# The two bodies behind a run-time branch on TensorE change places

## The chip, the cores and the metric

The kernel runs on one core of one Trainium2 chip. The metric is device time in microseconds (us), the median of three runs. A program on this chip is five instruction streams, one for each engine: TensorE (PE, which appears twice, as matmuls PE and as weight loads PEld), VectorE (DVE), ScalarE (ACT), GpSimd (POOL) and SyncE (SP, which here only starts DMAs). The streams meet only through semaphores.

## The reference

The input `x` is (16, 128, 256) and the context `v` has the same shape. The first layer is a decaying running average over the 128 tokens of each sequence, with keys from a layer norm of `x`; the second is a gated feed-forward layer with ternary weights.

```python
x = x + wkv(time_decay, time_first, layernorm(x), ctx_2048)
#   wkv, per step t:  y = (e1*aa + e2*v) / (e1*bb + e2), then aa, bb decay and take in k_t, v_t
xf = layernorm(x)
g = einsum('th,ih->ti', xf, gate_w) * gate_s      # gate_w, up_w: (704, 256), values -1, 0, 1
u = einsum('th,ih->ti', xf, up_w) * up_s
out = einsum('ti,hi->th', silu(g) * u, down_w) * down_s
x = x + out
```

## The kernel before

The 16 sequences are cut into 8 units of two sequences (256 tokens), and two units make a group of 512 tokens for the feed-forward part. All of `x`, `v` and the weights is loaded once, in the first 26 us, by DMAs that SP starts one after the other.

For a unit u, ScalarE makes `ek`, the exponentials of the normalised tokens (line L336). TensorE transposes them into the PSUM bank `ps_a` (`e_T(u)`, L600) and the weighted context into `ps_b` (`p_T(u)`, L609). VectorE runs two scans over time (`scan_e`, L487, into `sbe`; `scan_p`, L498, into `sbp`), and forms denominator and numerator (`denom`, L512; `numer`, L522). ScalarE takes the reciprocal by logarithm and exponential (`rden`, L347 and L354), GpSimd multiplies and adds the residual (L258, L264, into `xc`). Then TensorE transposes the result for the second norm (`x1_T(u)`, L619), VectorE takes its statistics (`stats2`, L529), ScalarE normalises (`norm2`, L370, into `nt`), and TensorE transposes back (`n_T(u)`, L627). ScalarE and VectorE split this into a rounded high part `xh` (L381) and a remainder `xl` (L545, `low_n`).

The feed-forward part multiplies both halves with the weights: `gate(n)` and `up(n)` (L645) into `ps_f`, `down(n)` (L660) into `ps_d`, for n from 0 to 23 (four groups of six blocks of 128 rows of the hidden layer). It needs rounded copies of the weights, `wgu_r` and `wd_r`. These are exact only when the weights have nothing in their low 16 bits. So the kernel checks that on the chip: ScalarE sums the low halves of both weight tensors (`wcheck`, L392), VectorE turns the sums into zero or one (`wany`, L453), TensorE adds them over the partitions (`count`, L668 and L669), and VectorE writes the integer `flag` (L457). With ternary weights the flag is 0.

TensorE alone reads the flag (L695), and it alone branches (L696). Up to there its stream has units 0 and 1; all the rest, from `e_T(2)` on, is `rest_of_program(exact)`, which is written into the program twice: once with the rounded weights (`True`) and once with the full ones (`False`). Each has 360 matmuls and 360 weight loads, in the same order and with the same waits. The other four engines don't branch. Every engine works its own list in the order written; all these orders were written out by hand.

The last matmul of the program is followed on VectorE by `finish(3)` (L574), then by the last two output DMAs of SP (L218), whose landing SP awaits before the closing barrier of all engines (L52).

Of the kernel before, what the change touches and what calls it, by code (L numbers as in the profile page):

```python
# [50 lines left out]
def build(nc, x_tok, x_ch, v_tok, v_ch, w_gu, w_d, vecs, out_ch):  # L51
    with ExitStack() as ctx:  # L52
# [253 lines left out]
        def _(act):  # L306
# [87 lines left out]
            def whi(_):  # L394

                act.wait_ge(s_wd, 16)
                nc.scalar.activation(wd_r[:, :, :], wd[:, :, :], ACT.Copy).then_inc(s_wdr, 1)
# [193 lines left out]
        def _(pe):  # L591
            def e_T(u):
                pe.wait_ge(s_ek, u + 1)
                if u == 0:
                    pe.wait_ge(s_ident, 1)
                else:
                    pe.wait_ge(s_den, u)
                for c in range(CC):
                    for b in range(UB):
                        last = nc.tensor.transpose(ps_a[:, c * UB + b, :], ek[:, u * UB + b, c * P:(c + 1) * P], ident[:, :])  # L600
                last.then_inc(s_eT, 1)

            def p_T(u):
                pe.wait_ge(s_pk, u + 1)
                if u >= 1:
                    pe.wait_ge(s_num, u)
                for c in range(CC):
                    for b in range(UB):
                        last = nc.tensor.transpose(ps_b[:, c * UB + b, :], vt[:, u * UB + b, c * P:(c + 1) * P], ident[:, :])  # L609
                last.then_inc(s_pT, 1)  # L610

            def x1_T(u):
                pe.wait_ge(s_x1, u + 1)
                if u >= 2:
                    pe.wait_ge(s_xl, u if u > 2 else 1)
                for b in range(UB):
                    for c in range(CC):
                        t0 = u * UT + b * T
                        last = nc.tensor.transpose(x1_bank(u)[:, b * C + c * P:b * C + (c + 1) * P], xc[:, c, t0:t0 + T],  # L619
                                                   ident[:, :])  # L620
                last.then_inc(s_x1T, 1)

            def n_T(u):
                pe.wait_ge(s_nt, u + 1)
                for b in range(UB):
                    for c in range(CC):
                        last = nc.tensor.transpose(x1_bank(u)[:, c * UT + b * T:c * UT + (b + 1) * T],  # L627
                                                   nt[:, u % 2, b, c * P:(c + 1) * P], ident[:, :])
                last.then_inc(s_nT, 1)

            def product(n, part, exact):

                g, m = divmod(n, MC)
                i = slot(n, part)
                if m == 0 and part == 0:
                    pe.wait_ge(s_xl, GU * (g + 1))
                if n == 0 and part == 0:
                    pe.wait_ge(s_wgur, 4)
                wait_slot_free(pe, i)
                tile = (m, FULL + m)[part] if m < FULL else 2 * FULL  # L640
                for c in range(CC):
                    for x in (xh, xl):
                        w, a = (wgu_r[:, c, tile, :], x[:, g % 2, c, :]) if exact else (
                            wgu[:, c, tile, :], x[:, g % 2, c, :].bitcast(F32))
                        last = nc.tensor.matmul(ps_f[:, i % RING, :], w, a, start=c == 0 and x is xh,  # L645
                                                stop=c == CC - 1 and x is xl)
                last.then_inc((s_gate, s_up)[part], 1)

            def down_(n, exact):
                g, m = divmod(n, MC)  # L650
                if n == 0:
                    pe.wait_ge(s_wdr, 1)
                if m == 0 and g >= 1:
                    pe.wait_ge(s_fin, CC * g)
                wait_low(pe, n)
                acts = (hh[:, m, :], hl[:, m, :]) if m < FULL else (hx[:, :],)
                for c in range(CC):
                    for i, a in enumerate(acts):
                        cs = slice(c * P, (c + 1) * P)
                        last = nc.tensor.matmul(ps_d[:, c, :], wd_r[:, m, cs] if exact else wd[:, m, cs],  # L660
                                                a if exact else a.bitcast(F32),
                                                start=m == 0 and i == 0, stop=m == MC - 1 and i == len(acts) - 1)
                    last.then_inc(s_dn, 1)
# [7 lines left out]
            def rest_of_program(exact):  # L671
                def gate(n):
                    product(n, 0, exact)

                def up(n):
                    product(n, 1, exact)

                def down(n):
                    down_(n, exact)

                e_T(2); x1_T(0); x1_T(1); p_T(2); e_T(3); n_T(0); n_T(1); p_T(3); e_T(4); x1_T(2); gate(0); gate(1)
                up(0); up(1); gate(2); n_T(2); gate(3); up(2); up(3); x1_T(3); down(0); gate(4); e_T(5); down(1)
                gate(5); up(4); n_T(3); down(2); e_T(6); x1_T(4); down(3); gate(6); up(6); gate(7); up(7); n_T(4)
                gate(8); gate(9); down(4); x1_T(5); up(8); down(5); up(9); gate(10); up(10); n_T(5); down(6); e_T(7)
                gate(11); down(7); gate(12); x1_T(6); gate(13); down(8); up(12); down(9); up(13); down(10); gate(14)
                n_T(6); down(11); gate(15); up(14); x1_T(7); up(15); down(12); gate(16); down(13); up(16); down(14)
                n_T(7); gate(17); down(15); gate(18); down(16); up(18); down(17); gate(19); up(19); gate(20); up(20)
                gate(21); down(18); gate(22); up(21); up(22); down(19); gate(23); down(20); down(21); down(22)
                down(23)
# [3 lines left out]
            pe.wait_ge(s_wd, 16)  # L693
            pe.wait_ge(s_flag, 1)
            found = pe.value_load(flag[0:1, 0:1], min_val=0, max_val=2 * P)  # L695
            with pe.If(found < 1):  # L696
                rest_of_program(True)
            with pe.Else():
                rest_of_program(False)
            pe.nop()  # L700


# [40 lines left out]
```

## Time and profile before

| | us |
|---|---|
| median of 3 runs | 110.58 (110.14 to 111.43) |
| the profiled execution's own time | 110.58 |
| its span, first to last instruction | 108.70 |
| TensorE busy with matmuls | 83.9 |
| ScalarE busy | 83.7 |
| VectorE busy | 80.8 |
| GpSimd busy | 66.4 |

The span is that of the instructions in the trace; 1.88 us of the profiled execution's time lie around it. Three engines are busy for three quarters of the span, so the chain that sets the end goes from one to the other: 36% of it is TensorE, 23% ScalarE, 13% GpSimd.

### The profile page before, as it was taken

How to read it: one execution, taken by the hardware profiler on the slowest of the kernel's cores; microseconds unless marked ns; L12 is line 12 of the kernel's file. 1: busy time of each engine (PE TensorE's matmuls, PEld its weight loads, DVE VectorE, ACT ScalarE, POOL GpSimd, SP SyncE). 2: the span in 40 equal slices, each digit the busy share in tenths (PEclk: the TensorE clock that was granted, in tenths of full speed). 3: DMA queues.
4: the chain of work that ended last, by engine and by line, in shares of the span. 5: the costliest groups of instructions: out<-in, count | busy, mean ns of one | idle time of the engine just before them, and what ended most of it. 6: DMA issues, size and time to landing. Idle time of an engine off the chain costs nothing.

```text
span 108.7 us, 1464 instructions
## 1 busy us (share of the span) xinstructions
PE 83.9 (77%) x380; PEld 64.7 (59%) x380; DVE 80.8 (74%) x169; ACT 83.7 (77%) x157; POOL 66.4 (61%) x100
## 2 busy tenths in 40 slices
PE   0016530549499999987999999999999999999930
PEld 0013320526396877755888768777777777877710
DVE  1726999699989999978999999896772457505460
ACT  4274899989989998999999899999965844464400
POOL 2025965898743598896596658984997603373500
PEclk9999999999999999999999999999999999999996
DMA  2999999995000000000000050000050000500005
GB/s 49 282 334 401 388 366 366 372 380 210 3 0 0 6 3 0 0 0 0 0 0 0 0 193 0 6 3 0 0 193 3 0 0 12 187 0 0 0 21 184
DMA packets 6458, 10.77 MB, mean 99 GB/s; under 512 B 560, under 2 KB 3632, under 8 KB 6320
## 3 DMA queue, kind: packets, MB, share of 16 engines
q1 hardware_dynamic: 6304, 10.62, 27.5%
q8 instruction: 5, 0.08, 0.3%
q10 hardware_dynamic: 144, 0.03, 0.2%
q14 instruction: 5, 0.04, 0.1%
HBM read 8.55 MB, written 2.10 MB: 98 GB/s over the span
## 4 chain that ended last, share of the span: by engine, by line
PE 36%; ACT 23%; POOL 13%; DMA 8%; issue 8%; DVE 6%; SPq 1%; DVEq 1%; POOLq 0%; ACTq 0%
PE ps_f L645 21%; PE ps_d L660 10%; DMA wgu<-w_gu 8%; POOL hl L294 4%; POOL yk L258 4%; ACT L308 4%; ACT rden L354 3%; ACT ek L336 3%; ACT junk L392 3%; ACT rden L347 2%; POOL xc L264 2%; PE ps_x L627 2%; ACT sil L406 2%; DVE sbe L487 2%; PE ps_a L600 2%
## 5 line engine op out<-in xcount | busy, mean ns | idle before, releaser
L645 PE MATMUL ps_f<-xh,wgu_r 128*128 128x512 f32 x88 | 35.7, 406 | 0.1
L645 PE MATMUL ps_f<-xl,wgu_r 128*128 128x512 f32 x88 | 34.8, 395 | 0.0
L294 POOL TENSOR_TENSOR hl<-h,hh 128x512 fp32r<-128x512 f32 x20 | 25.7, 1294 | 10.5 <-ACT hh L417 10.3
L559 DVE SCALAR_TENSOR_TENSOR h<-ps_f,vec,sil 128x512 f32<-128x512 f32 (+1 forms) x24 | 17.9, 747 | 10.5 <-PE ps_f L645 5.8
L645 PEld LDWEIGHTS ps_f<-xh,wgu_r 128*128 128x128 f32 x88 | 16.5, 188 | 4.8 <-ACT sil L406 0.6
L645 PEld LDWEIGHTS ps_f<-xl,wgu_r 128*128 128x128 f32 x88 | 16.6, 188 | 3.4
L600 PE MATMUL ps_a<-ident,ek 128*128 128x128 f32 x32 | 7.0, 359 | 12.8 <-ACT ek L336 11.9
L660 PE MATMUL ps_d<-hh,wd_r 128*128 128x512 f32 x40 | 16.5, 412 | 0.4 <-POOL hl L294 0.3
L406 ACT ACTIVATE sil<-ps_f,vec 128x512 f32<-128x512 f32 x20 | 13.5, 687 | 3.1 <-PE ps_f L645 2.9
L660 PE MATMUL ps_d<-hl,wd_r 128*128 128x512 f32 x40 | 15.8, 395 | 0.0
L417 ACT ACTIVATE hh<-h 128x512 fp32r<-128x512 f32 x20 | 12.3, 626 | 4.3 <-DVE h L559 4.0
L258 POOL TENSOR_TENSOR yk<-num,rden 128x508 f32<-128x508 f32 x8 | 10.2, 1274 | 6.7 <-DVE num L522 3.7
L600 PEld LDWEIGHTS ps_a<-ident,ek 128*128 128x128 f32 x32 | 5.2, 188 | 13.8 <-ACT ek L336 13.6
L487 DVE TENSOR_TENSOR_SCAN sbe<-decay,ps_a 128x512 f32<-128x512 f32 x8 | 9.7, 1215 | 3.8 <-PE ps_a L600 3.5
L308 ACT ACT_TABLE_LOAD x8 | 10.3, 1283 | 1.3 <-PEq L737 1.2
L336 ACT ACTIVATE ek<-xt,nb,rs 128x256 f32<-128x256 f32 x16 | 8.7, 590 | 2.7 <-POOL nb L236 2.7
L264 POOL TENSOR_TENSOR xc<-xc,yk 128x508 f32<-128x508 f32 x8 | 10.2, 1281 | 0.6
L498 DVE TENSOR_TENSOR_SCAN sbp<-decay,ps_b 128x512 f32<-128x512 f32 x8 | 9.7, 1210 | 0.5 <-issue 0.2
L660 PEld LDWEIGHTS ps_d<-hh,wd_r 128*128 128x128 f32 x40 | 7.5, 188 | 3.0 <-POOL hl L294 1.4
L660 PEld LDWEIGHTS ps_d<-hl,wd_r 128*128 128x128 f32 x40 | 7.5, 188 | 1.5
L370 ACT ACTIVATE nt<-ps_x,nb,rs 128x256 f32<-128x256 f32 x14 | 7.1, 556 | 1.4 <-POOL nb L280 1.3
L545 DVE TENSOR_TENSOR xl<-ps_x,xh 128x512 fp32r<-128x512 f32 x7 | 4.8, 686 | 3.8 <-ACT xh L381 3.8
(72 smaller groups left out, 134.4 us busy)
## 6 DMA issues: line engine op xcount, KB each, us to landing
xt<-x_tok SPq DMA_DIRECT2D x8, 256.0 KB, 9.0
xc<-x_ch SPq DMA_DIRECT2D x4, 512.0 KB, 10.1
out_ch<-xc SPq DMA_DIRECT2D x8, 256.0 KB, 2.5
wgu<-w_gu SPq DMA_DIRECT2D x1, 1408.0 KB, 8.9
vt<-v_tok SPq DMA_DIRECT2D x2, 512.0 KB, 9.0
vc<-v_ch SPq DMA_DIRECT2D x2, 512.0 KB, 9.1
wd<-w_d SPq DMA_DIRECT2D x1, 768.0 KB, 10.3
vec<-vecs ACTq DMA_DIRECT2D x1, 25.0 KB, 2.5
```

The source lines that it names most:

```text
L258: nc.gpsimd.tensor_tensor(yk[:, u % 2, :, 1:T], num[:, u % 2, :, 1:T], rden[:, u % 2, :, 1:T], ALU.mult).then_inc(s_y, 1)
L264: nc.gpsimd.tensor_tensor(later(xc, u), later(xc, u), yk[:, u % 2, :, 1:T].rearrange("p (c b) t -> p c b t", c=CC), ALU.add).then_inc(s_x1, 1)
L294: nc.gpsimd.tensor_tensor(hl[:, m, :], h[:, n % HS, :], hh[:, m, :].bitcast(F32), ALU.subtract).then_inc(s_hl, 1)
L308: nc.scalar.preload_act_table_set(name)
L336: last = nc.scalar.activation(ek[:, b, :], xt[:, b, :], ACT.Exp, scale=rs1[:, b:b + 1], bias=nb1[:, b:b + 1])
L406: nc.scalar.activation(sil[:, n % 2, :], f, ACT.Silu, scale=vec[:, V_GS + m:V_GS + m + 1]).then_inc(s_sil, 1)
L417: nc.scalar.activation(hh[:, m, :], h[:, n % HS, :], ACT.Copy).then_inc(s_hh, 1)
L487: nc.vector.tensor_tensor_scan(sbe[:, u % 2, :, :].rearrange("p q t -> p (q t)"), decay[:, :, :].rearrange("p q t -> p (q t)"), ps_a[:, :, ...
L559: nc.vector.scalar_tensor_tensor(h[r, n % HS, :], ps_f[r, slot(n, 1) % RING, :], vec[r, V_US + m:V_US + m + 1], sil[r, n % 2, :], ALU.mult ...
L600: last = nc.tensor.transpose(ps_a[:, c * UB + b, :], ek[:, u * UB + b, c * P:(c + 1) * P], ident[:, :])
L645: last = nc.tensor.matmul(ps_f[:, i % RING, :], w, a, start=c == 0 and x is xh, stop=c == CC - 1 and x is xl)
L660: last = nc.tensor.matmul(ps_d[:, c, :], wd_r[:, m, cs] if exact else wd[:, m, cs], a if exact else a.bitcast(F32), start=m == 0 and i == ...
```

## The change

The condition is turned round, and with it the order in which the two bodies stand. Before, the body with the rounded weights stood first and the branch went to the other when the flag was above 0. Now the body with the full weights stands first, and the one with the rounded weights stands behind it, as the other branch. The flag's value, and which of the bodies it selects, are as before: with these inputs the rounded one.

```diff
             found = pe.value_load(flag[0:1, 0:1], min_val=0, max_val=2 * P)
-            with pe.If(found < 1):
+            with pe.If(found > 0):
+                rest_of_program(False)
+            with pe.Else():
                 rest_of_program(True)
-            with pe.Else():
-                rest_of_program(False)
             pe.nop()
```

The streams of VectorE, ScalarE, GpSimd and SyncE are the same row for row. On TensorE the rows up to the branch are the same too. These are they in the changed program, from the count of the check on; the two rows of L600 behind the branch belong to the body that stands first.

```order
L668 MATMUL ps_d<-wany,ones 1x1 [waits s_wany,s_ones]
L669 MATMUL ps_d<-wany,ones 1x1
L695 TENSOR_LOAD flag [waits s_flag,s_wd,s_wgu]
L695 ISA x2
L696 COMPARE_AND_BRANCH
L600 MATMUL ps_a<-ident,ek 128x128 [waits s_den,s_ek]
L600 MATMUL ps_a<-ident,ek 128x128 x3
```

Nothing moved here but what the branch skips: the L600 behind it is now that of the full weights.

On TensorE between the two bodies, before (`wd_r` are the rounded weights, `wd` the full ones):

```order
L660 MATMUL ps_d<-hl,wd_r 128x512
L660 MATMUL ps_d<-hx,wd_r 128x512 [waits s_hx]
L660 MATMUL ps_d<-hx,wd_r 128x512
L696 UNCONDITIONAL_BRANCH
L600 MATMUL ps_a<-ident,ek 128x128 [waits s_den,s_ek]
```

and now:

```order
L660 MATMUL ps_d<-hl,wd 128x512
L660 MATMUL ps_d<-hx,wd 128x512 [waits s_hx]
L660 MATMUL ps_d<-hx,wd 128x512
L696 UNCONDITIONAL_BRANCH
L600 MATMUL ps_a<-ident,ek 128x128 [waits s_den,s_ek]
L600 MATMUL ps_a<-ident,ek 128x128 x3
```

The branch over the second body closed the executed body before; now it closes the one that isn't executed, and the L600 behind it is the first instruction of the executed one.

On TensorE at the program's end, before:

```order
L660 MATMUL ps_d<-hh,wd 128x512
L660 MATMUL ps_d<-hl,wd 128x512
L660 MATMUL ps_d<-hx,wd 128x512 [waits s_hx]
L660 MATMUL ps_d<-hx,wd 128x512
L698 UNCONDITIONAL_BRANCH
L52 UNCONDITIONAL_BRANCH
```

and now:

```order
L660 MATMUL ps_d<-hh,wd_r 128x512
L660 MATMUL ps_d<-hl,wd_r 128x512
L660 MATMUL ps_d<-hx,wd_r 128x512 [waits s_hx]
L660 MATMUL ps_d<-hx,wd_r 128x512
L698 UNCONDITIONAL_BRANCH
L52 UNCONDITIONAL_BRANCH
```

The executed body now runs up to the program's end, where the other stood.

## Rows read from the trace of the kernel before

**Rows 1.** The page: span, busy time by engine, and the instruction queue q8.

```profile
span 108.7 us, 1464 instructions
PE 83.9 (77%) x380; PEld 64.7 (59%) x380; DVE 80.8 (74%) x169; ACT 83.7 (77%) x157; POOL 66.4 (61%) x100
...
q8 instruction: 5, 0.08, 0.3%
```

**Rows 2.** TensorE's queue at L695, L696: durations ns min/median/max, first and last start us.

```profile
L695 PEldq TENSOR_LOAD <-flag x1: 492/492/492, 16.7 to 16.7; - x1
L696 PEldq COMPARE_BRANCH  x2: 86/1857/3628, 17.6 to 103.7; - x2
```

**Rows 3.** Timeline of TensorE: start us, us, what, idle before it and releaser.

```profile
15.91 0.19 PE L669 MATMUL ps_d<-wany,ones 128*1 128x1 f32 x2
20.28 1.12 PE L600 MATMUL ps_a<-ident,ek 128*128 128x128 f32 x4 [4.17 <-ACT ek L336]
21.18 1.06 PE L619 MATMUL ps_x<-ident,xc 128*128 128x128 f32 x4
23.83 1.12 PE L619 MATMUL ps_d<-ident,xc 128*128 128x128 f32 x4 [1.58 <-POOL xc L264]
...
29.55 1.12 PE L627 MATMUL ps_d<-ident,nt 128*128 128x128 f32 x4
...
31.90 0.60 PE L619 MATMUL ps_x<-ident,xc 128*128 128x128 f32 x4
32.26 0.49 PE L645 MATMUL ps_f<-xh,wgu_r 128*128 128x512 f32 x1
```

**Rows 4.** Timeline of VectorE, same columns.

```profile
21.50 1.22 DVE L487 TENSOR_TENSOR_SCAN sbe<-decay,ps_a 128x512 f32<-128x512 f32 x1 [0.88 <-PE ps_a L600]
...
26.28 1.22 DVE L498 TENSOR_TENSOR_SCAN sbp<-decay,ps_b 128x512 f32<-128x512 f32 x1 [0.19 <-PE ps_b L609]
...
31.33 0.69 DVE L545 TENSOR_TENSOR xl<-ps_d,xh 128x512 fp32r<-128x512 f32 x1 [0.15 <-ACT xh L381]
```

**Rows 5.** Timeline of ScalarE, same columns.

```profile
23.73 0.91 ACT L347 ACTIVATE rden<-den,elift 128x254 f32<-128x254 f32 x2 [0.35 <-DVE den L512]
...
28.48 1.02 ACT L370 ACTIVATE nt<-ps_d,nb,rs 128x256 f32<-128x256 f32 x2
```

**Rows 6.** Windows: stretch, length, busy us and (instructions) of PE, PEld, DVE, ACT, POOL; clock, DMA share, GB/s.

```profile
31.70:50.00 18.30, 17.43 (x88) 13.26 (x86) 17.01 (x33) 17.82 (x34) 13.34 (x20) 1.00 0.01 1
50.00:73.00 23.00, 22.62 (x105) 17.67 (x106) 22.14 (x43) 22.13 (x38) 16.55 (x26) 1.00 0.07 24
73.00:100.00 27.00, 26.87 (x121) 21.20 (x120) 14.47 (x24) 17.64 (x30) 15.20 (x16) 1.00 0.11 40
```

**Rows 7.** DMA, 103.6 to 107.3 us: busy tenths in 40 slices; queue: packets, MB, share.

```profile
DMA  0000000000800000000000004999899841699999
...
q8 instruction: 1, 0.02, 2.1%
```

**Rows 8.** DMA, 17.5 to 20.3 us.

```profile
DMA  9999999989989999999989999999999899999899
...
DMA packets 629, 1.06 MB, mean 380 GB/s; under 512 B 36, under 2 KB 183, under 8 KB 629
...
q1 hardware_dynamic: 629, 1.06, 106.4%
```

**Rows 9.** Closing line L52 (columns as rows 2), and the last output DMAs in SP's timeline.

```profile
L52 PEldq DRAIN x1: 68/68/68, 107.3 to 107.3; - x1
L52 SPq COMPARE_BRANCH x1: 33/33/33, 108.3 to 108.3; - x1
...
105.04 1.20 SPq L218 DMA_DIRECT2D out_ch<-xc  x2
```

**Rows 10.** DMA, 107.3 to 108.7 us.

```profile
DMA  9969350000200000000090000000000000000000
...
q8 instruction: 1, 0.02, 5.4%
```

**Rows 11.** Windows between the starts of TensorE's instruction packets (columns as rows 6).

```profile
0.00:37.20 37.20, 18.21 (x80) 14.00 (x81) 29.67 (x78) 29.79 (x66) 20.77 (x44) 1.00 0.66 230
37.20:68.00 30.80, 29.60 (x144) 22.83 (x143) 29.13 (x55) 29.69 (x53) 23.94 (x34) 1.00 0.05 18
68.00:90.20 22.20, 22.07 (x102) 17.18 (x101) 14.24 (x28) 17.29 (x29) 15.28 (x18) 1.00 0.07 24
```

## The prediction

> **What bounds the kernel now.** I read the page first, for the engines' shares, then the chain that ended last, then the timelines of the engines around the branch, because the diff touches nothing but that branch. The page shows three engines busy for 74 to 77% of the span [rows 1], so no one engine bounds the whole. But TensorE does from 31.7 us on: in the three stretches from there to 100 us it is busy for 17.43 + 22.62 + 26.87 = 66.92 of 68.30 us [rows 6]. Whatever sets the start of the first `gate` product, at 32.26 us [rows 3], therefore sets nearly everything behind it. The question is what lies between the branch, at 17.6 us [rows 2], and that product.
>
> Three things are to be seen there. First, after its two small matmuls of the check TensorE does nothing until `e_T(2)` at 20.28 us, an idle time of 4.17 us that ScalarE's `ek` ends [rows 3]. The branch sits inside this hole: it starts at 17.6 and took 86 ns [rows 2], so about 20.28 - 17.7 = 2.6 us of cover are left. Second, `e_T(2)` is awaited: VectorE stood idle for 0.88 us and started the scan of unit 2 the moment it came [rows 4]. Third, from 21.50 us VectorE, and from 23.73 us ScalarE, work without a gap of note up to what `gate(0)` needs: VectorE's only idle times over 0.1 us are 0.19 and 0.15, up to `xl` at 31.33 [rows 4], and ScalarE waits 0.35 us for `den` at 23.73 and then runs on to `nt` of unit 1, which ends at 29.50 [rows 5]. Both have unit 2's work written ahead of unit 1's norm, so a late `e_T(2)` delays `gate(0)`, although `gate(0)` doesn't use unit 2.
>
> **The change, part by part.** The instructions executed are the same ones, apart from the branches. The first body's 360 matmuls and 360 weight loads (380 of each are executed in all, 20 before the branch) [rows 1] now stand between the branch and its target. Three costs follow.
>
> *The branch at 17.6 us is now taken, across one body.* The trace has just such a jump: at the end, TensorE jumps from behind the rounded body over the full one, the same 720 instructions, and that is the second record of L696, at 103.7 us: 3.628 us, where the branch that was not taken cost 0.086 [rows 2]. What it waits for can be seen in the DMA view: one instruction packet of 16 KB on queue q8 starts at slice 10 of 40, about 104.6 us, and takes 2.1% of 16 engines' 3.7 us, 1.24 us; the jump is over at 107.3 [rows 7]. So the jump is 0.9 us to the packet, 1.25 us of packet, 1.4 us until the stream goes on. The three packets before it belong to running straight on: TensorE took 144 + 143 instructions from the first to the second and 102 + 101 from there to the third [rows 11], some 250 per packet. 720 instructions are nearly three packets, and three sequential packets had not brought the jump's target in at the end. The new jump is exactly as long, so I expect it to miss too.
>
> The price at the new place has two ends. Below: the same 3.63 us. The jump ends at 17.6 + 3.6 = 21.2, and `e_T(2)` starts then instead of at 20.28: 0.95 us late. Not below that, since I see no reason why the fetch should go faster at this place than on quiet DMA engines. Above: the DMA engines aren't quiet. At 104.6 us nothing else moved [rows 7]; from 17.5 to 20.3 us queue q1 alone keeps all 16 engines busy, 106.4% by packet times at 380 GB/s [rows 8], and no instruction packet was fetched under such a load anywhere in this trace. If the packet gets half of its engine, it takes 2.5 us for 1.25, and the jump 3.63 + 1.25 = 4.88. If all three parts double, 7.3 us, and `e_T(2)` is 17.6 + 7.3 - 20.28 = 4.6 us late. I take the middle between no load and half an engine, 4.25 us, because 2.4 of the 3.6 us are not the packet's transfer: the jump ends at 21.85 to 21.9, and `e_T(2)` starts at 21.9, 1.6 to 1.65 us late.
>
> The pages bear on this. The Trainium skill (DMA: Bandwidth & Descriptors, Queues, rings and completion order) says that each DMA engine goes round between the queues that have work, a packet at a time. By it the fetch waits for its turn and shares, but doesn't queue behind the whole backlog of q1; no run here shows it yet. By half an engine's share the time would be 112.8.
>
> *What the delay becomes.* VectorE's scan starts late by all of it; 0.19 us of idle at 26.28 may absorb a part on that engine, ScalarE's line none [rows 4, 5]. TensorE itself catches up (it waited 1.58 us at 23.83 [rows 3]), which doesn't help, since the two others carry the delay to `xl` and `nt`. Behind 32.26 us only 1.38 us in 68.3 are idle on TensorE [rows 6], and those gaps are waits for work that has moved with it. So of 1.65 us I let 0.05 go: +1.6 us.
>
> *The jump at the end goes.* 3.63 us less on TensorE's queue from 103.7 to 107.3. The cover is the last output: SP starts it from 105.04, and its landing lets SP on at 108.3, a full microsecond after TensorE's closing drain at 107.3 [rows 9]. So the span gains nothing, and would gain nothing if the jump were free. Around the span it could: TensorE fetches one more packet at slice 20 of 40, 108.0 us, for 5.4% of 16 engines' 1.4 us = 1.2 us, to 109.2, beyond the span's end [rows 10]. I put this at 0, with -1.88 us, all of what lies around the span, as its far end.
>
> Sum, against the profiled execution's own 110.58 us, which is also the median: 110.58 + 1.6 + 0 = **112.2 us**. (A run of this kernel tells about 1% from no change; the three runs before spread over 1.3 us.)
>
> **The rivals.**
>
> *The jump costs its idle price.* 17.6 + 3.63: `e_T(2)` is 0.95 late, less up to 0.2 absorbed: 111.3 to 111.5. For it: the packet is one of thousands. Against it: the engines are full.
>
> *The fetch is held up badly.* 4.6 us late gives 115.2. For it: SP's own issues at that time are held by a full queue; against it: q8 is a queue of its own.
>
> *The target is on the chip already, and the jump is nearly free.* Then the hole of 2.6 us hides it: 110.6. For it: no instruction packet of q8 is seen before 37.2 us, after 161 instructions [rows 11], so something had been loaded ahead of the start, and I can't see how much. Against it: the equally long jump at the end missed [rows 2, 7]. The Trainium skill points this way (Runtime: NRT & Kernel Launch, Instruction fetch mechanics): it gives TensorE's instruction memory as 2048 instructions, in which this whole program, some 1,500, would stay. The jump at the end speaks against that here.
>
> *Faster, by the closing.* If what ends the run after the span needs TensorE's next code, the packet from 108.0 to 109.2 [rows 10], and then 1.4 us as after the packet of the jump, gives 110.6, the run's own time. In the changed kernel that code comes in sequence, long before the end. The gain is at most 1.88 us; it decides where it exceeds the delay at the branch. With the idle price, 110.58 + 0.85 - 1.88 = 109.5; with my price, 110.58 + 1.6 - 1.88 = 110.3. Nothing in the trace shows that the closing waits.
>
> *TensorE's speed at the start.* Four transposes take 1.12 us up to 29.55 and 0.60 at 31.90 [rows 3], so the faster of its two clocks comes at about 31.5, after 3 us of steady work, though the granted clock reads 1.00 throughout. If it comes at the same moment with the work 1.65 us later, up to half of that is given back on the path from 29 to 32 us, 111.4; if it comes a similar bit later, as much is lost, 113.0. This widens the range on both sides and moves the forecast to neither.
>
> **How the numbers follow.** Delay between 1.2 and 3.3 us, my forecast with the load and clock bounds (111.7 to 113.9): 0.48. Idle price (111.3 to 111.6, with 0.04 of it ending above 1%): 0.20. Held up badly: 0.08. Nearly free: 0.08. Closing gain: 0.16, of which 0.05 faster by over 1% and 0.11 within. Slower by over 1%: 0.48 + 0.08 + 0.04 = 0.60. Faster: 0.05. Within 1%: 0.35. The range reaches from the closing gain at my price, 110.3, to 113.9; outside are the fetch held up badly and the gain of over 1%, 0.13, and a little of the tails.
>
> **What the profile after would show.** L696 with one long record at 17.6 us, of about 4.25 us, and none at 103.7. A q8 packet starting near 18.5 us and taking over 1.25 us. `e_T(2)` at 21.9 and released by the branch, not by `ek`; VectorE's idle before its scan up from 0.88 to 2.5 us; `gate(0)` at 33.9; all later stages moved by the same, SP's end at 109.9, and TensorE's drain right behind its last matmul. I am wrong if the branch is short, if the scan is late but `gate(0)` isn't, or if the span grows and the time doesn't.

## The result, and the profile after

The changed kernel is slower: 114.98 us (median of 4 runs, 114.43 to 115.22) against 110.8 (4 runs, 110.14 to 111.43), a ratio of 1.037 with a 95% interval of 1.030 to 1.045. I had forecast 112.2 us in a range of 110.3 to 113.9. The direction was right, the size was not: +4.2 us in place of +1.6. The ratios, here and below, are taken over fast executions alone, without those that ran slower as a whole, so they need not be the quotient of the medians beside them.

The profiled execution took 114.74 us, with a span of 112.9. So 1.8 us lie around the span, as before, and the whole difference is inside it.

The page of the changed kernel, lines as in [rows 1]:

```profile
span 112.9 us, 1463 instructions
PE 83.7 (74%) x380; PEld 64.9 (57%) x380; DVE 80.9 (72%) x169; ACT 83.7 (74%) x157; POOL 66.5 (59%) x100
...
q8 instruction: 5, 0.08, 0.3%
```

All engines do the same work in the same busy time as before; what grew is idle time. The branch, read from TensorE's queue as in [rows 2], shows it at once:

```profile
L696 PEldq COMPARE_BRANCH  x1: 6323/6323/6323, 17.9 to 17.9; - x1
```

There is one record now. It stands at the start, it is 6.32 us long, and the one at the end is gone. The timeline of TensorE around it, against [rows 3]:

```profile
16.22 0.19 PE L669 MATMUL ps_d<-wany,ones 128*1 128x1 f32 x2
24.34 1.09 PE L600 MATMUL ps_a<-ident,ek 128*128 128x128 f32 x4 [7.93 <-issue]
25.22 1.06 PE L619 MATMUL ps_x<-ident,xc 128*128 128x128 f32 x4
26.08 1.06 PE L619 MATMUL ps_d<-ident,xc 128*128 128x128 f32 x4
...
33.59 1.12 PE L627 MATMUL ps_d<-ident,nt 128*128 128x128 f32 x4
...
36.16 0.60 PE L619 MATMUL ps_x<-ident,xc 128*128 128x128 f32 x4
36.52 0.48 PE L645 MATMUL ps_f<-xh,wgu_r 128*128 128x512 f32 x1
```

`e_T(2)` is 4.06 us later, and its idle time is no longer ended by `ek` but by "issue": nothing in the profile that another engine did. The two groups behind it run without the gap of 1.58 us that stood between them before, because TensorE is now the late one. VectorE, against [rows 4]:

```profile
25.54 1.22 DVE L487 TENSOR_TENSOR_SCAN sbe<-decay,ps_a 128x512 f32<-128x512 f32 x1 [4.61 <-PE ps_a L600]
...
30.05 1.19 DVE L498 TENSOR_TENSOR_SCAN sbp<-decay,ps_b 128x512 f32<-128x512 f32 x1
...
35.37 0.69 DVE L545 TENSOR_TENSOR xl<-ps_d,xh 128x512 fp32r<-128x512 f32 x1 [0.21 <-ACT xh L381]
```

and ScalarE, against [rows 5]:

```profile
27.77 0.91 ACT L347 ACTIVATE rden<-den,elift 128x254 f32<-128x254 f32 x2 [4.03 <-DVE den L512]
...
32.52 1.02 ACT L370 ACTIVATE nt<-ps_d,nb,rs 128x256 f32<-128x256 f32 x2
```

Both carry the delay whole: 4.04 us at the scan, 4.04 at `rden`, 4.04 at `nt`, and 4.04 at `xl`. From there to the end TensorE is as dense as before. These are the windows of [rows 6], moved by 4.3 us:

```profile
36.00:54.30 18.30, 17.37 (x86) 13.17 (x85) 16.73 (x33) 17.54 (x34) 13.39 (x20) 1.00 0.00 1
54.30:77.30 23.00, 22.60 (x105) 17.64 (x106) 22.14 (x43) 22.13 (x38) 16.54 (x26) 1.00 0.07 24
77.30:104.30 27.00, 26.87 (x121) 21.17 (x120) 14.48 (x24) 17.66 (x30) 15.19 (x16) 1.00 0.11 40
```

TensorE is busy for 66.84 of 68.30 us, against 66.92. `gate(0)` starts at 36.52 instead of 32.26, 4.26 us late: 0.2 us come on top between `n_T` and the first product, and the span ends 4.2 us later.

What made the branch long is in the DMA view. First the stretch from the branch's start at 17.9 to 21.6 us, then that from 21.6 to the branch's end and a little on:

```profile
DMA packets 965, 1.38 MB, mean 373 GB/s; under 512 B 61, under 2 KB 521, under 8 KB 965
...
q1 hardware_dynamic: 965, 1.38, 107.0%
```

```profile
DMA packets 570, 1.03 MB, mean 383 GB/s; under 512 B 32, under 2 KB 112, under 8 KB 569
...
q1 hardware_dynamic: 569, 1.02, 103.0%
q8 instruction: 1, 0.02, 2.6%
```

For 3.7 us after the branch no instruction packet moves. Then one does (it starts at 21.64 us, 3.8 us behind the branch's start at 17.85), for 2.6% of 16 engines' 2.7 us = 1.1 us, which is no longer than the 1.25 us at the quiet end of the kernel before [rows 7], and 1.4 us later the stream goes on. So the load didn't slow the packet. It held it back before it started: 3.8 us in place of 0.9.

### The profile page after: what moved, and what is told of

Its sections match the earlier page's. It is cut to its first block, busy times and chain, and to the rows that moved or that the text cites. A ratio compares the mean times of both kernels' runs of the same rounds, so it can differ in the third digit from the quotient of the medians.

```text
span 112.9 us, 1463 instructions
## 1 busy us (share of the span) xinstructions
PE 83.7 (74%) x380; PEld 64.9 (57%) x380; DVE 80.9 (72%) x169; ACT 83.7 (74%) x157; POOL 66.5 (59%) x100
## 4 chain that ended last, share of the span: by engine, by line
PE 35%; ACT 23%; POOL 13%; issue 10%; DMA 8%; DVE 6%; SPq 1%; DVEq 1%; POOLq 0%; ACTq 0%
PE ps_f L645 20%; PE ps_d L660 9%; DMA wgu<-w_gu 8%; POOL hl L294 3%; POOL yk L258 3%; ACT L308 3%; ACT rden L354 3%; ACT ek L336 3%; ACT junk L392 3%; ACT rden L347 2%; POOL xc L264 2%; PE ps_x L627 2%; ACT sil L406 2%; DVE sbe L487 2%; PE ps_a L600 2%
## 5 line engine op out<-in xcount | busy, mean ns | idle before, releaser
L559 DVE SCALAR_TENSOR_TENSOR h<-ps_f,vec,sil 128x512 f32<-128x512 f32 (+1 forms) x24 | 17.9, 748 | 10.5 <-PE ps_f L645 5.8
L600 PE MATMUL ps_a<-ident,ek 128*128 128x128 f32 x32 | 7.2, 368 | 15.9 <-ACT ek L336 8.0
L600 PEld LDWEIGHTS ps_a<-ident,ek 128*128 128x128 f32 x32 | 5.1, 190 | 17.2 <-ACT ek L336 8.6
L347 ACT ACTIVATE rden<-den,elift 128x254 f32<-128x254 f32 x16 | 7.2, 498 | 4.1 <-DVE den L512 4.0
```

The lines of the kernel that those rows point to most:

```text
L559: nc.vector.scalar_tensor_tensor(h[r, n % HS, :], ps_f[r, slot(n, 1) % RING, :], vec[r, V_US + m:V_US + m + 1], sil[r, n % 2, :], ALU.mult ...
```

## The experiments

Theory: the jump misses, so TensorE waits for a packet of code, and the input loads hold the start of that packet back by some 2.8 us; beyond the 2.7 us of cover until `ek` the lateness of `e_T(2)` is the whole loss. The rivals: a taken branch is dear by itself; the first far jump is dear wherever and whenever it stands; the jump costs something more than the lateness; the price grows with the length of the jump.

Times of before are those of the same chip, and the ratios are to them.

**The branch taken, its target near.** The first body becomes one instruction:

```diff
             with pe.If(found > 0):
-                rest_of_program(False)
+                pe.nop()
             with pe.Else():
                 rest_of_program(True)
```

> The changed kernel with the first body, the one that isn't executed, cut down to a single no-operation, so that the branch at 17.9 us is still taken but its target is two instructions away. (The full-weight body is left out; with these inputs it isn't used.) If it is the fetch of far code that costs, the record of the branch falls from 6.3 us to about 0.1, e_T(2) starts at its old 20.3 us, and the time is that of the kernel before, 110.8 +- 0.4. If a taken branch costs by itself, the record stays at several us and the time near 114 to 115. There is no jump at the end either; if that jump or its following fetch had cost time around the span, this comes out up to 1.9 us below the kernel before.

Measured: 111.16 us against 111.48, ratio 1.000 (0.996 to 1.004). The branch in this kernel's TensorE queue (here and below with the columns of [rows 2]):

```profile
L696 PEldq COMPARE_BRANCH  x1: 221/221/221, 17.5 to 17.5; - x1
```

A taken branch costs 0.22 us, inside the cover. The loss is the fetch. This kernel has no jump at the end either and is not faster, so the end's jump and the packet behind it cost nothing that these runs can tell (the interval is 0.5 us to either side). The closing rival, with its gain of up to 1.88 us, is gone.

**The lateness alone.** The kernel before, with one more wait in the executed body:

```diff
+                pe.wait_ge(s_xc[2], 16)
                 e_T(2); x1_T(0); x1_T(1); p_T(2); ...
```

> The kernel before, branch order untouched, with one more wait on TensorE ahead of e_T(2): for the landing of the third of the four residual loads, near 24.5 us. No far jump is taken at the start, only the lateness is made by hand. If the lateness of e_T(2) is the whole cost, the time rises by as much as e_T(2) is late (24.5 to 24.8 against 20.3 us), to 115.0 to 115.4. If the jump costs something beyond that (later fetches, other engines held up), this kernel stays clearly under the changed one for the same start of e_T(2), at 113 or so. VectorE's idle time before the scan of unit 2 should be about 4.9 us.

Measured: 117.17 us against 111.48, ratio 1.055 (1.048 to 1.063). The load landed later than I had put it: `e_T(2)` starts at 25.80 in TensorE's timeline.

```profile
25.80 1.12 PE L600 MATMUL ps_a<-ident,ek 128*128 128x128 f32 x4 [9.80 <-DMA xc<-x_ch]
```

To read the step I take the run with the near target, from the same chip: apart from the branches it executes the same instructions without the wait, and it has `e_T(2)` at 20.22 and a span of 109.4. So the step is 5.58 us late, the span (114.9) 5.5 us longer, and the time 5.7 us. In the changed kernel 4.06 us late gave 4.2. The lateness passes through one to one (the forecasts of 115.0 to 115.4 and of 4.9 us idle before the scan, which was 6.5, were for a landing at 24.5), and no further cost of the jump is to be seen. The jump at the end takes 3.69 us in this run, about as in the kernel before.

**The jump later, after the loads.** Five steps that both bodies begin with are written once, ahead of the branch:

```diff
             e_T(0); p_T(0); e_T(1); p_T(1); count()
+            e_T(2); x1_T(0); x1_T(1); p_T(2); e_T(3)
...
-                e_T(2); x1_T(0); x1_T(1); p_T(2); e_T(3); n_T(0); n_T(1); ...
+                n_T(0); n_T(1); ...
```

> The changed kernel with five steps that both bodies begin with (e_T(2), x1_T(0), x1_T(1), p_T(2), e_T(3)) written once ahead of the branch. The jump is then taken near 27 us, when the input loads have landed (26.2 us), across 20 matmuls less. If data transfers are what makes it 6.3 us, it is back to 3.6 us; n_T(0), next on TensorE, was due at 28.6 and starts at 30.6 or so, and the time is 110.8 + 2.0 = 112.8. If the first far jump costs 6.3 us wherever it stands, n_T(0) starts at 33.3 and the time is 115.5.

Measured: 112.11 us against 111.48, ratio 1.008 (1.004 to 1.012). The branch, then TensorE's timeline on both sides of it, then the DMA view of the stretch from 25.8 to 29.6 us:

```profile
L697 PEldq COMPARE_BRANCH  x1: 3737/3737/3737, 25.8 to 25.8; - x1
```

```profile
25.59 1.06 PE L600 MATMUL ps_a<-ident,ek 128*128 128x128 f32 x4
29.60 1.12 PE L627 MATMUL ps_x<-ident,nt 128*128 128x128 f32 x4 [2.94 <-ACT nt L370]
```

```profile
DMA  0020000000800002000000000000000000000000
...
q8 instruction: 1, 0.02, 2.2%
```

The packet starts in slice 10, 1.0 us behind the branch, and the jump is back to 3.74 us. TensorE's queue reaches the branch at 25.8, not at 27, while the last transposes still run, which I had not counted; so the loss is below 1 us, not 2. Note that the profile names ScalarE's `nt` as what ended the idle time at 29.60, where in fact the jump did (25.81 + 3.74 = 29.54): a wait is put down to the last semaphore, and a fetch has none.

**The jump at its place, without load.** SP holds all loads from that of unit 4 on:

```diff
+            sp.wait_ge(s_eT, 3)
             load_x(4); load_x(5); load_v(2); load_res(1)
```

> The changed kernel with all loads from that of unit 4 on held back until e_T(2) is done, so that the DMA engines are idle from about 15 us, before the jump at 17.9 us. Only the record of the branch is looked at; the time is worse, since the later loads come late. If data in the DMA queues delay the fetch, the record is 3.6 us, with the instruction packet 0.9 us behind the branch's start. If the place in the program makes it long, it stays at 6.3 us with the packet 3.7 us behind.

The branch in this kernel, and its DMA view from 17.9 to 21.8 us:

```profile
L697 PEldq COMPARE_BRANCH  x1: 3892/3892/3892, 17.9 to 17.9; - x1
```

```profile
DMA  0000000000000006000000000000000000000000
...
q8 instruction: 1, 0.02, 1.5%
```

Slice 15 of 40 is 1.5 to 1.6 us behind the branch. (The time, 120.66 us, is that of late loads.) Same place, same code, quiet engines: 3.9 us. The place in the program is not what makes it 6.3. (Why the packet starts at 1.6 us here and at 0.9 to 1.0 in the other quiet jumps, which is 0.3 us of the record, isn't shown.)

**The jump at the end, under load.** The mirror image, in the kernel before: 2 MB of the input are loaded once more from the last gate product on.

```diff
+                    if g == 3 and c == 0:
+                        sp.wait_ge(s_gate, 24)
+                        for i in range(4):
+                            load_x(2 * i, True)
+                            load_x(2 * i + 1, True)
                     sp.wait_ge(s_fin, CC * g + c + 1)
...
             sp.wait_ge(s_out, 16 * GROUPS * CC)
+            sp.wait_ge(s_dum, 128)
```

> The kernel before, with 2 MB of its input loaded once more, from the moment the last gate product is done (about 100 us), so that the DMA engines are busy when TensorE takes its jump at the end, near 103.7 us. (The second loading serves nothing, and the last output is queued behind it, so the time rises.) If data in the queues are what lengthens a jump, the record at the end grows from 3.63 us to about 6.3. If it is the place early in the program, it stays at 3.6.

The two branch records of this kernel:

```profile
L704 PEldq COMPARE_BRANCH  x2: 86/3047/6008, 17.6 to 104.3; - x2
```

6.01 us where [rows 2] has 3.63, with the packet starting at 107.4, 3.1 us behind the branch. The time is 114.88 against 111.5 us, ratio 1.041 (1.028 to 1.054); the last outputs take 5.9 us to land instead of 2.5, behind the second loading, so the time says nothing on the jump. Load alone turns the short jump into a long one, and its absence the long one into a short one.

**How far a jump may go.** The body that isn't executed is replaced by plain matmuls:

```diff
+            def fill(n):
+                for i in range(n):
+                    nc.tensor.matmul(ps_d[:, 0, :], wd[:, 0, 0:P], h[:, 0, :], start=True, stop=True)
...
             with pe.If(found > 0):
-                rest_of_program(False)
+                fill(140)
```

With 140, with 240 and with 50 of them:

> The changed kernel with the body that isn't executed replaced by 140 plain matmuls, so that the branch at about 17.9 us is taken across some 280 instructions in place of 720. (The full-weight body is left out; it isn't used with these inputs.) TensorE's sequential packets come one per some 250 instructions, the first of them only at about 37 us. If two packets' worth of code is on the chip at the start, the target, some 340 instructions in, is there: the record of the branch is about 0.2 us and the time that of the kernel before. If only the packet being worked on is there, it misses: 6.3 us and about +4.2 us.

> The same with 240 matmuls, so the jump goes across some 480 instructions to a target some 540 in. With two packets' worth at the start it misses, as the full-length jump does: about 6.3 us and +4.2 us. With three or more it is there and the branch takes 0.2 us. If the price of a jump grows with its length rather than with a miss, this one lies between that of 280 and that of 720.

> The changed kernel with the body that isn't executed replaced by 50 plain matmuls: the branch is taken across some 100 instructions, to a target some 150 in, inside the first packet's worth. (The full-weight body is left out.) A jump across 280 missed just as those across 480 and 720 did. If only the packet being executed can be jumped in, this one takes 0.2 us and the time is that of the kernel before; if any jump over more than a few instructions misses, it is 6.3 us and +4.2 us again.

Measured, in this order, the branch record of each:

```profile
L700 PEldq COMPARE_BRANCH  x1: 6316/6316/6316, 17.8 to 17.8; - x1
```

```profile
L700 PEldq COMPARE_BRANCH  x1: 6316/6316/6316, 17.3 to 17.3; - x1
```

```profile
L700 PEldq COMPARE_BRANCH  x1: 367/367/367, 17.6 to 17.6; - x1
```

and 114.73, 115.15 and 111.0 us, ratios 1.035 (1.025 to 1.046), 1.039 (1.029 to 1.049) and 0.999 (0.993 to 1.005); the first two rest on two runs each. The first result broke my expectation, and its cause was my count, made explicit here because the expectations above carry it. A matmul with full 32-bit weights that isn't a transpose is one row of the program and four instructions on the chip, as the one matmul of L668, in the kernel before, shows under its own line:

```profile
L668 PEld LDWEIGHTS ps_d<-wany,ones x2: 79/80/81, 15.8 to 15.9; 128*1 128x1 f32 x2
L668 PE MATMUL ps_d<-wany,ones x2: 163/163/163, 15.9 to 15.9; 128*1 128x1 f32 x2
```

So 50, 140 and 240 fillers are 200, 560 and 960 instructions. One more run was chosen to tell this reading from the other that fitted the three, 95 fillers:

> The changed kernel with 95 plain matmuls in place of the body that isn't executed (the full-weight body is left out). The runs with 50, 140 and 240 such matmuls gave a branch of 0.37, 6.32 and 6.32 us. A matmul with 32-bit weights that isn't a transpose is one row of the program but four instructions in the trace (the check's L668 shows two weight loads and two matmuls), so these jumps went across 200, 560 and 960 instructions, not half as many, and the first packet ends some 215 instructions in. Reading one: the packet being executed and the next are there at the start, up to some 470 in; this jump, across 380 to a target some 430 in, finds its target: 0.3 us, and the time is that of the kernel before. Reading two: only the packet being executed is there and each filler is two instructions; the target, 240 in, is outside: 6.3 us and +4 us.

Its branch record:

```profile
L700 PEldq COMPARE_BRANCH  x1: 363/363/363, 17.5 to 17.5; - x1
```

110.99 us against 111.46, ratio 0.998 (0.993 to 1.004). The first reading holds: targets some 250 and 430 instructions in are found, those some 610 and 1,010 in are not. Two packets' worth are there at the start, and beyond them the price is one step, 6.3 us, whatever the length. A jump of 380 costs 0.14 us more than one of 2.

In the run with 50 fillers there is a small proof of what the load holds back. Its jump enters the second packet and so asks for the third, which TensorE doesn't need yet: that packet starts at 21.5, 3.6 us behind the branch's end, and nobody waits for it.

**What of the load holds the packet.** The run without load once more, with 3 MB of filler loads where the held ones stood, in pieces of 1 KB or 8 KB, as three DMAs or, with 1 KB, as twelve:

```diff
+            for t, flat in (...):        # the free halves of xt, vc and h
+                sp.dma_start(t.rearrange(flat), w_gu[:, 0:2048]).then_inc(s_dum, 16)      # 8 KB
+            sp.wait_ge(s_eT, 3)
+            sp.wait_ge(s_dum, 48)
```

VectorE, too, waits for the fillers ahead of its first gated product, since they write into `h`; that comes behind the jump.

> The changed kernel with the loads from unit 4 on held back until e_T(2) is done, and 3 MB of filler loads in their place, in pieces of 1 KB, that keep all DMA engines busy from about 15 to 23 us. (The real loads then come late, so only the jump is read.) The instruction packet's start behind the branch's start was 3.7 us under the real load (pieces of 1 and 2 KB, mean 57 to 80 ns each) and 1.0 to 1.6 on quiet engines. If the packet waits behind the pieces already handed to its DMA engine, and these are limited in number, pieces of 46 ns give a start about 2.5 to 3.3 us behind the branch. If the packet only takes turns with the data, the start is about 1.1 us behind the branch, here as with large pieces.

> The same as the run with filler of 1 KB pieces, same 3 MB, but in pieces of 8 KB, some 340 ns each. If the packet waits behind a limited number of pieces handed to its engine, all 24 pieces of an engine count and it starts only when the filler is done, near 23 us, 5 us behind the branch, for a jump of 7.5 us or more. If it takes turns with the data, it starts 1.1 to 1.8 us behind. If a limited number of bytes (or of microseconds) is what it waits behind, the start is the same as with 1 KB pieces.

> The run with 1 KB filler pieces once more, same 3 MB, but started as twelve DMAs of 256 KB in place of three of 1 MB. The packet started 4.1 us behind the branch with 1 KB pieces and 3.6 us with 8 KB pieces, 2.6 to 3.1 us later than on quiet engines; one DMA of 1 MB takes an engine 2.5 to 2.9 us. If the packet waits out a DMA's share on its engine, it now starts 1.0 + 0.7 = 1.7 us behind the branch and the jump is about 4.2 us. If it waits out a fixed amount of queued data or time whatever DMAs this belongs to, it stays at 3.6 to 4.1 us and the jump at 6.3.

The branch records with 1 KB, with 8 KB and with twelve DMAs:

```profile
L703 PEldq COMPARE_BRANCH  x1: 6616/6616/6616, 17.3 to 17.3; - x1
```

```profile
L702 PEldq COMPARE_BRANCH  x1: 6056/6056/6056, 17.4 to 17.4; - x1
```

```profile
L704 PEldq COMPARE_BRANCH  x1: 6596/6596/6596, 17.6 to 17.6; - x1
```

| load at the jump | branch us | packet starts behind the branch, us |
|---|---|---|
| none | 3.89 | 1.6 |
| filler, 3 DMAs, 1 KB pieces | 6.62 | 4.1 |
| filler, 3 DMAs, 8 KB pieces | 6.06 | 3.6 |
| filler, 12 DMAs, 1 KB pieces | 6.60 | 4.1 |
| the real loads (changed kernel) | 6.32 | 3.8 |

The 4.1 us with 1 KB pieces lie outside both of the first expectations, 2.5 to 3.3 us and 1.1. The wait is neither a number of pieces (1 KB and 8 KB differ by 0.5 us, not by a factor) nor a DMA's share (three and twelve are equal). It isn't the queue's whole backlog either: in the changed kernel the loads kept the engines full until about 25 us, with a rest until 28, and the packet went at 21.6.

A fixed amount of queued data or a fixed time is left, and the rates in the traces lean to the data. Until the packet starts the engines move 348 GB/s with 1 KB pieces, 424 with 8 KB and 373 under the real loads. Over the 1.6 us of the quiet jump the three waited 2.5, 2.0 and 2.2 us, which is some 54, 53 and 52 KB for each of the 16 engines: an estimate, from one trace each. At the program's end it would be 40 KB (2.2 us over the quiet 0.9, at 293 GB/s), where the engines were not quite full. No run tests this, so what holds the packet stays open.

## Why the prediction was wrong

*The place of the loss* was right: the branch is taken, misses, and waits for one packet on queue q8; the hole of 2.6 us ahead of `e_T(2)` covers the first part.

*The price of the jump* is the step that failed. The sum had 4.25 us, from the idle 3.63 and half of a doubled transfer; measured were 6.32. I had split the idle jump rightly into 0.9 + 1.25 + 1.4 us, and then let the load act on the transfer alone. It acted on the part before it: 3.8 + 1.1 + 1.4. The upper end I had myself worked out, all three parts doubled, 7.3 us, contained it, but I gave the way to it 0.08 and ended the range at a delay of 3.3 us, where 4.06 was measured. With no packet fetched under load anywhere in the trace, nothing entitled me to a middle so near the lower end. The doubling was an assumption too, no row showed it; but between 3.6 and 7.3 the middle, 5.5, would have given 113.4, and the range should have gone on to the upper end, 115.2, which was worked out.

The rest of the delay at `e_T(2)`: its old start was 20.28, and 17.85 + 6.32 gives 24.2, of which 0.3 us are a branch that came later in this execution (17.85 against 17.55).

*The Trainium skill's rule that I weighed* (the Trainium skill, DMA: Bandwidth & Descriptors, Queues, rings and completion order: a DMA engine goes round between its queues, a packet at a time) would by my reading, half of its engine for the fetch, have given 112.8. I took a packet for one piece; the same section has it as some 9 to 17 descriptors, drained before the engine turns to the next queue. Either way a turn grows with the size of the pieces, but the fetch waited 2.5 us longer than on quiet engines behind pieces of 1 KB and 2.0 behind pieces of 8 KB. The measurement decides: under the loads of this kernel a code fetch starts 3.6 to 4.1 us behind the jump.

*The delay passes on whole*: right. I let 0.05 us go and nothing went; the lateness made by hand showed 5.58 us late and 5.5 us longer.

*The jump at the end is free*: right, for the reason given, the last output's landing. *No gain around the span*: right, 1.84 us lie around it against 1.88.

*The length of the jumps*: I wrote that both go across 720 instructions, and ahead of the prediction that each body has 360 matmuls and 360 weight loads. Counted as the filler runs and L668 have it, the full-weight body has 96 transposes of two instructions and 264 matmuls of four, 1,248 in all. The argument needed only that both jumps go across the same body, so it survived, but the "nearly three packets" were nearly five, and the whole program is some 2,000 instructions, not 1,500.

*The rival that the target is on the chip* was wrong for this jump. What it drew on (the Trainium skill, Runtime: NRT & Kernel Launch, Instruction fetch mechanics) also says that only two blocks of code are held and that a jump out of them stalls for a fetch. The four filler runs agree with this, and not with a memory of 2048 instructions: two packets' worth were there, the third wasn't.

*TensorE's clock*: its share was small. `e_T(4)` took 0.97 us for its four transposes where it took 0.76 before, since the faster clock came later relative to the work: here the granted clock reads 0.50, the lower of its two levels, from 32.7 to 36.1 us, and `e_T(4)` starts at 35.35; before, where it reads 1.00 throughout, the durations in [rows 3] put the change at about 31.5, with `e_T(4)` at 31.31. That 0.2 us is what comes on top between 4.04 and 4.26.

## What to carry to other kernels

Where a program branches at run time, put the body that is executed right behind the branch, and judge a jump by whether its target lies within the code already fetched, not by its length. Here a jump out of it cost 3.6 to 3.9 us on quiet DMA engines and 6.0 to 6.6 while bulk loads ran, and it is free when something else is awaited for that long, as at the end of this kernel. If the likely body can't stand first, move common work ahead of the branch until the loads are done: that brought the loss from 3.7% down to 0.8% here. No version beat the kernel before.

## What the runs showed of the hardware that I had not expected

- A code fetch under bulk loads isn't slower but starts later: 3.6 to 4.1 us behind the jump at the start of the program, 3.1 us at its end, against 0.9 to 1.6 us on quiet engines. The packet itself takes 0.9 to 1.5 us in either case.
- A jump into the packet next in line costs 0.36 us, one to the instruction after next 0.22, and one that isn't taken 0.09.
- A matmul with full 32-bit weights that isn't a transpose is four instructions in the code that is fetched, one with rounded weights two. By this count the full-weight body is 1,248 instructions long and the rounded one 720.
